# Row-sum inverse of cross-attention: from one VectorE reciprocal to ScalarE logarithm and exponential with a Newton step

### What does this kernel compute?

```python
x = layernorm(x + self_attention(x))            # 16 heads of 16, ALiBi bias, 2048 tokens
x = layernorm(x + cross_attention(x, ctx))      # below: 16 heads of 64, 1601 context rows
x = layernorm(x + ffn(x))                       # quantised, depthwise convolution, SiLU

# cross attention (x, cond, mask, Wq, Wkv, Wo, bo)
q = heads(x @ Wq) * DH ** (-0.5)
k, v = heads(cond @ Wkv)
dots = einsum('bhid,bhjd->bhij', q, k)
dots = where(mask, dots, -max)                  # key mask and a causal mask
attn = softmax(dots, axis=-1)                   # exp(dots - row max) / row sum
out  = einsum('bhij,bhjd->bhid', attn, v)
return out @ Wo + bo
```

### What does the change do?

The reciprocal of the row sums `s` is taken in another way. ScalarE computes the logarithm of the sums from PSUM and then `r = exp(-ln s)` in SBUF. VectorE makes one Newton step of it and multiplies with the output: `t = s * r`, `t = (t - 2) * r`, both written over the sums in PSUM, and `att = -t * o`. The PSUM bank is free (`aux_used`) after the third operation; before, it was free after the reciprocal. `total` starts from 1e-18 instead of 1e-35. One table set with both functions is loaded by hand at the kernel's start, and the Silu table at the start of the feed-forward block. The order of the items stays.

```diff
--- before.py
+++ after.py
@@ -259,7 +259,7 @@
 
             @block.scalar
             def _(act):
-                done = 0
+                act.preload_act_table_set("natural_log_exp_and_others")
                 for u, (kind, a, n) in enumerate(units):
                     if u in (2, 4, 6):
                         i = u // 2 - 1
@@ -979,7 +979,7 @@
     for n, (key, _) in enumerate(tiles):
         tiles_until[set_of[key[:3]]] = n + 1
     SRING, RING, SETS = 3, 3, 3
-    pieces_until = lambda p, c: sum(len(pieces(XQS[i % 2][1])) for i in range(2 * p + c + 1))
+    sums = [n for n, it in items if it[0] == "sum"]
     last_of = lambda kind, p, c: max(n for n, it in items if it[:3] == (kind, p, c)) + 1
     with ExitStack() as ctx:
         sb = lambda name, shape, dt: ctx.enter_context(nc.sbuf_tensor(name, shape, dt))
@@ -1013,7 +1013,9 @@
         shift_in = sem("shift_in")
         dense_out = sem("dense_out")
         rows_in = sem("rows_in")
-        normalised = sem("normalised")
+        inverse_guess = sem("inverse_guess")
+        ln_done = sem("ln_done")
+        newton = sem("newton")
         att_out = [sem(f"att_out{c}") for c in range(2)]
 
         s_ps = lambda n: m.psum[:, n % SRING, :]
@@ -1052,7 +1054,7 @@
 
                 def output(p, c):
                     q0, n = XQS[c]
-                    sp.wait_ge(normalised, pieces_until(p, c))
+                    sp.wait_ge(aux_used, last_of("sum", p, c))
                     sp.dma_start(d.att_x[p][:, q0:q0 + n], att[:, c, 0:n]).then_inc(att_out[c], 16)
 
                 projections_out(0)
@@ -1086,7 +1088,7 @@
                         if p:
                             pool.wait_ge(aux_ready, last_of("sum", p - 1, c))
 
-                        nc.gpsimd.memset(total[:, c, :, 0:n], 1e-35).then_inc(total_zero, 1)
+                        nc.gpsimd.memset(total[:, c, :, 0:n], 1e-18).then_inc(total_zero, 1)
                         pool.wait_ge(total_zero, s + 1)
                     else:
                         pool.wait_ge(sum_done, i)
@@ -1100,7 +1102,7 @@
                     n = XQS[c][1]
                     act.wait_ge(pv_done, sets_until(p, c))
                     if p:
-                        act.wait_ge(normalised, pieces_until(p - 1, c))
+                        act.wait_ge(aux_used, last_of("sum", p - 1, c))
                     nc.scalar.activation(o_sb[:, c, 0:n], o_ps[:, 0:n], ACT.Copy).then_inc(o_copied, 1)
 
                 def hi_part(n, it):
@@ -1114,6 +1116,21 @@
                     act.wait_ge(aux_ready, n + 1)
                     nc.scalar.activation(dense[:, i, q0:q0 + w], aux(n)[:, 0:w], ACT.Copy).then_inc(hi_done, 1)
 
+                def guess_inverse(n, it):
+
+
+
+                    if it[0] != "sum":
+                        return
+                    i, w = sums.index(n), pieces(XQS[it[2]][1])[it[3]][1]
+                    r = recip[:, i % 2, 0:w]
+                    if i >= 2:
+                        act.wait_ge(aux_used, sums[i - 2] + 1)
+                    act.wait_ge(aux_ready, n + 1)
+                    nc.scalar.activation(r, aux(n)[:, 0:w], ACT.Ln).then_inc(ln_done, 1)
+                    act.wait_ge(ln_done, i + 1)
+                    nc.scalar.activation(r, r, ACT.Exp, scale=-1.0).then_inc(inverse_guess, 1)
+
                 for x in head:
                     hi_part(*x)
                 for n, (key, _) in enumerate(tiles):
@@ -1128,14 +1145,18 @@
                                          scale=1.0 / XONE).then_inc(exp_done, 1)
                     if kt == 0 and h == 0 and hi == XQS[c][1] and (p or c):
                         copy_outputs((2 * p + c - 1) // 2, 1 - c)
+                    for x in after[key]:
+                        guess_inverse(*x)
                 copy_outputs(XP - 1, 1)
+                for x in tail:
+                    guess_inverse(*x)
 
             @block.vector
             def _(dve):
                 for c in range(2):
                     nc.vector.memset(mx[c][:], -3.0e38).then_inc(mx_preset, 1)
                 dve.wait_ge(mx_preset, 2)
-                his = norms = 0
+                his = 0
                 for n, it in items:
                     bank, p = aux(n), it[1]
                     dve.wait_ge(aux_ready, n + 1)
@@ -1179,15 +1200,20 @@
                     else:
                         c = it[2]
                         q0, w = pieces(XQS[c][1])[it[3]]
-                        norms += 1
-                        r = recip[:, norms % 2, 0:w]
-                        nc.vector.reciprocal(r, bank[:, 0:w]).then_inc(aux_used, 1)
+                        i = sums.index(n)
+                        r, total_ps = recip[:, i % 2, 0:w], bank[:, 0:w]
+                        dve.wait_ge(inverse_guess, i + 1)
+                        nc.vector.tensor_tensor(total_ps, total_ps, r, ALU.mult).then_inc(newton, 1)
+                        dve.wait_ge(newton, 2 * i + 1)
+                        nc.vector.scalar_tensor_tensor(out=total_ps, in0=total_ps, scalar=2.0, in1=r,
+                                                       op0=ALU.subtract, op1=ALU.mult).then_inc(newton, 1)
                         dve.wait_ge(o_copied, 2 * p + c + 1)
                         if it[3] == 0 and p:
                             dve.wait_ge(att_out[c], 16 * p)
-                        dve.wait_ge(aux_used, n + 1)
-                        nc.vector.tensor_tensor(att[:, c, q0:q0 + w], o_sb[:, c, q0:q0 + w], r,
-                                                ALU.mult).then_inc(normalised, 1)
+                        dve.wait_ge(newton, 2 * i + 2)
+                        nc.vector.scalar_tensor_tensor(out=att[:, c, q0:q0 + w], in0=total_ps, scalar=-1.0,
+                                                       in1=o_sb[:, c, q0:q0 + w], op0=ALU.mult,
+                                                       op1=ALU.mult).then_inc(aux_used, 1)
 
             @block.tensor
             def _(pe):
@@ -1645,6 +1671,7 @@
 
             @block.scalar
             def _(act):
+                act.preload_act_table(ACT.Silu)
                 def silu(mt):
                     act.wait_ge(tap2, mt + 1)
                     nc.scalar.activation(a[:, mt], a[:, mt], ACT.Silu).then_inc(silu_done, 1)
```

### What does the profiler show before the change?

The page is one execution under the profiler, slowest core; times in us unless marked ns, Lnnn a source line. Parts: engine busy times, 40 slices in busy tenths (PEclk is TensorE's granted clock), DMA queues, the critical chain, the costliest instruction groups (busy, mean ns, idle before and its releaser), DMA issues. The chain is left out here.

```text
span 1616.4 us, 22943 instructions
## 1 busy us (share of the span) xinstructions
PE 1268.1 (78%) x8402; PEld 602.9 (37%) x8402; DVE 1148.7 (71%) x2611; ACT 740.6 (46%) x1366; POOL 595.6 (37%) x285
## 2 busy tenths in 40 slices
PE   3789899999999767788889898989898885294234
PEld 2423233333333246434444444444444332172023
DVE  6588788788788057478676767778685751986777
ACT  2226677777777833112333243333333342316922
POOL 9100000000000003034756475656566696423634
PEclk9969999999999996888999899999999997596667
DMA  3550012031000032530403112131313001610001
GB/s 99 107 106 2 2 26 30 2 42 14 2 1 2 1 146 78 143 62 13 103 21 92 32 51 62 53 71 53 71 46 78 13 10 55 209 54 0 1 0 53
DMA packets 36615, 81.01 MB, mean 50 GB/s; under 512 B 5985, under 2 KB 16322, under 8 KB 36102
## 3 DMA queue, kind: packets, MB, share of 16 engines
q1 hardware_dynamic: 36310, 79.27, 18.8%
q0 software_dynamic: 192, 0.27, 0.2%
HBM read 51.33 MB, written 28.19 MB: 49 GB/s over the span
## 5 line engine op out<-in xcount | busy, mean ns | idle before, releaser
L1094 POOL TENSOR_TENSOR total<-total,xprobs 128x1410 f32<-128x1410 f32 (+12 forms) x160 | 398.0, 2488 | 287.8 <-ACT xprobs L1127 282.7
L1127 ACT ACTIVATE xprobs<-psum 128x193 f32<-128x193 f32 (+5 forms) x560 | 223.1, 428 | 441.6 <-PE psum L1268 220.5
L492 ACT ACTIVATE probs<-psum,c 128x512 f32<-128x512 f32 (+3 forms) x640 | 351.3, 624 | 153.2 <-PE psum L598 87.8
L1163 DVE CUSTOM_DVE_ANT_0 xjunk<-psum,contraction_rows 128x512 f16<-128x512 f32 (+3 forms) x448 | 239.7, 583 | 80.1 <-PE psum L1222 41.7
L519 DVE TENSOR_REDUCE mx<-psum 128x1 f32<-128x512 f32 x384 | 251.7, 685 | 50.1 <-PE psum L559 49.1
L559 PE MATMUL psum<-contraction_rows 128*128 128x512 f16 (+3 forms) x640 | 219.5, 363 | 12.3 <-PEq L184 8.6
L594 PE MATMUL psum<-contraction_rows 128*128 128x512 f16 (+3 forms) x640 | 211.4, 352 | 3.2 <-DMA contraction_rows<-shift_T_rows 3.2
L1249 PE MATMUL psum<-xprobs,v_st 128*64 128x193 f32 (+5 forms) x1120 | 188.8, 454 | 7.9 <-ACT xprobs L1127 7.6
L1217 PE MATMUL psum<-KHL,QHH 128*128 128x512 f16 (+3 forms) x448 | 149.7, 355 | 47.7 <-DVE xdense L1151 18.7
L1267 PE MATMUL psum<-QHH,KHL 128*128 128x193 f16 (+5 forms) x560 | 168.2, 306 | 2.6 <-ACT xprobs L1127 2.4
L1268 PE MATMUL psum<-contraction_rows,KM 128*128 128x193 f16 (+5 forms) x560 | 167.0, 303 | 0.0
(11 more groups left out here) (187 smaller groups left out, 1679.7 us busy)
## 6 DMA issues: line engine op xcount, KB each, us to landing
xdense_qk<-xdense SPq DMA_DIRECT2D x32, 400.2 KB, 4.0
contraction_rows<-dense_qk SPq DMA_DIRECT2D x32, 256.0 KB
QHH<-xdense_qk SPq DMA_DIRECT2D x16, 400.2 KB, 7.0
KHL<-xdense_qk SPq DMA_DIRECT2D x16, 400.2 KB, 6.9
at<-att_x SPq DMA_DIRECT2D x3, 2048.0 KB, 8.3
att_x<-att SPq DMA_DIRECT2D x8, 448.0 KB, 2.5
contraction_rows<-xdense_qk SPq DMA_DIRECT2D x8, 400.2 KB, 10.2
KM<-xdense_qk SPq DMA_DIRECT2D x8, 400.2 KB, 11.4
```

Source lines behind the costliest of these rows:

```text
L492: nc.scalar.activation(probs[:, i % SETS, j, q0:], s_ps(n)[:, q0:], ACT.Exp, bias=bias[:, kt - CT * c + CT * (NCH - 1), hh:hh + 1], scale= ...
L1094: nc.gpsimd.tensor_tensor(total[0:rows, c, :, q0:n], total[0:rows, c, :, q0:n], probs[0:rows, i % SETS, :, q0:n], ALU.add).then_inc(sum_do ...
L1127: nc.scalar.activation(probs[0:rows, i % SETS, h, lo:hi], s_ps(n)[0:rows, 0:hi - lo], ACT.Exp, scale=1.0 / XONE).then_inc(exp_done, 1)
L1163: nc.vector.tensor_tensor_reduce(out=junk[0:rows, n % RING, 0:keys], in0=bank[0:rows, 0:keys], in1=m.key_add[0:rows, k0:k0 + keys], scale= ...
```

### What were the times without the change?

| what | before |
|---|---|
| time, median of 3 runs | 1617.65 us (1616.86 to 1619.76) |
| span of the profiled execution | 1616.4 us |
| TensorE busy | 1268.1 us (78%) |
| VectorE busy | 1148.7 us (71%) |
| ScalarE busy | 740.6 us (46%) |
| GpSimd busy | 595.6 us (37%) |
| window of 920 to 1000 us: TensorE, VectorE, ScalarE, GpSimd busy | 71.16, 56.68, 27.04, 49.04 us |
| window of 1080 to 1160 us: the same | 69.90, 58.95, 28.33, 50.02 us |
| reciprocals of the sums | 32, from 740.2 to 1363.7 us |

### What was predicted before the run?

TensorE was taken as the cross-attention stage's bound, waiting mainly for VectorE and DMAs. Waits 15 us, stage end 2 and table load 1.3 summed to about 18 us less: 1600 us, between 1586 and 1611 us.

### What happened to the run time?

The edit saved 3.0% of the run time.

The changed kernel took 1569.04 us, the median of four runs (1567.94 to 1572.56); the kernel before took 1618.61 us beside it (1616.86 to 1619.76). The ratio is 0.9704 (95% interval 0.9687 to 0.9721): 49.6 us less. The spans of the two profiled executions are 1567.1 and 1616.4 us, 49.3 us apart.

The account below looks back on a forecast made before the run.

Parts of the forecast that it names:

- Where the stage is bound: Cross-attention stage: TensorE busy 70 to 71 us of every 80, waiting for little else than VectorE and DMAs.
- The prices of the operations: Cross-attention inverses: three VectorE operations at 0.69 us per 512 columns, ScalarE activations about 0.55 us; some 70 us leave VectorE.
- Why the product was slow: Multiplication of 512 columns on VectorE: 3.56 us while GpSimd added, 0.69 us with GpSimd idle or a PSUM operand.
- The part of the waits that comes back: TensorE's waits in cross-attention: some 35 us that the inverses may have caused, 15 us of them counted on.
- TensorE can win only what it waited: Cross-attention: TensorE's gain limited to its waits, 18.0 us for projections' low parts, 6.3 us for copied shifts, and smaller ones.
- The end of the stage and the table load: Cross-attention's end: last multiplication leaves about 2 us earlier; Silu table load of 1.28 us moves to an idle place.
- The other side: ScalarE, waiting in order for sums, delays exponentials: up to 32 us exposed, 1632 us in all; slower 0.04.

### Why the prediction missed the size

Faster was forecast, by about 18 us, to 1600 us with a range of 1586 to 1611 us. The kernel took 1569.04 us, 49.6 us less than before: outside the range. The main cause of the outcome is that VectorE, which works in program order, no longer sits for 8 to 11 us on each chunk's inverse and product: they took 150.0 us in all, and their replacement takes 55.7 us. TensorE therefore waits 30.6 us less in the cross-attention stage, from its first to its last score tile (idle 46.1 in place of 76.7 us), and with fewer and shorter gaps its clock is at the lower of its two levels for 20.8 us in place of 68.5 us, which takes another 19.3 us off matmuls that did not change (busy 562.8 in place of 582.1 us).

**Where the stage is bound: right.** TensorE was said to be the bound, waiting for little but VectorE and DMAs. Its waits for VectorE fell from 50.8 to 20.5 us, those for DMAs and for ScalarE stayed at 15 and 9.3 us.

**The prices of the operations: right, but not their sum.** Operations of 0.69 us for 512 columns were expected on VectorE, and 0.70, 0.70 and 0.69 us were measured; 0.55 us for each activation on ScalarE, and 0.50 and 0.54 us were measured on the mean. But VectorE's work was put at about 10 us in a turn afterwards and 70 us less in eight turns. By the same prices the three operations are 7 us in a turn, and VectorE was busy 90.9 us less.

**Why the product was slow: right, from a row that does not show it.** It was put down to GpSimd's work beside it. The operation of 0.69 us that was named as reading PSUM beside that work began at 967.96 us, when GpSimd was idle (its work had ended at 967.55 us and went on at 970.47 us). The rest bears the reading out. With both operands in SBUF it took 3.56 us in the kernel before, started at 974.98 us and ended at 978.54 us; GpSimd's adds beside it (start, us, names) were

```profile
970.47 7.51 POOL L1094 TENSOR_TENSOR total<-total,xprobs 128x1792 f32<-128x1792 f32 x2 [2.92 <-ACT xprobs L1127]
```

and ended at 977.98 us, so the product ended 0.56 us behind them. With one operand in PSUM it took 0.69 us beside the same work: in the changed kernel it began at 955.75 us, while GpSimd added from 951.75 to 959.28 us. The Trainium skill, "SBUF — State Buffer", section "Who interferes with whom", states that an instruction of VectorE with two SBUF inputs contends with one of GpSimd that reads SBUF, and that one with at most one SBUF input, outside certain faster modes, does not. The trace agrees, with 3.56 and 0.69 us. The run that moved only the product to PSUM took 1584.93 us against 1615.64, the run that replaced only the reciprocal 1592.44 us: 30.7 and 23.2 us, so both parts count, and their sum of 53.9 us is near the 49.6 us of the change. In both runs the bank of sums was also held until the product was done, and TensorE waited for it 9.2 and 15.8 us in place of 4.2, so neither is the price of its part alone.

**The part of the waits that comes back: mis-sized.** Some 35 us of waits were thought to come from the inverses and 15 us were counted on. 30.3 us came back. No reason was given for counting on less than half. New waits did not take the place of the old ones, and with the inverse left out altogether the stage took 611.1 us against 608.9, so the change had already taken the inverse off TensorE's path there.

**"TensorE can win only what it waited": this step failed.** It put the clock at nothing, and 19.3 us of the gain are TensorE's busy time. Before, TensorE mostly stopped twice in short order at the start of a turn, for a DMA and then for the projection's low part behind the products. Its timeline in one such turn (idle time before in brackets):

```profile
1066.30 0.22 PE L1217 MATMUL psum<-KHL,QHH 128*128 128x128 f16 x1 [2.35 <-DMA KM<-xdense_qk]
...
1069.18 0.39 PE L1217 MATMUL psum<-KHL,QHH 128*128 128x256 f16 x1 [2.33 <-DVE xdense L1151]
...
1070.57 2.40 PE L1249 MATMUL psum<-xprobs,v_st 128*64 128x256 f32 x8
```

In the changed kernel the same eight matmuls at the start of a turn, with the clock at 1.00:

```profile
962.73 1.30 PE L1275 MATMUL psum<-xprobs,v_st 128*64 128x256 f32 x8
```

The windows of another turn before, in which the stops were 3.42 us for the DMA and 1.01 us for the low part, show the clock (stretch, its length, busy us and count of PE, PEld, DVE, ACT and POOL, granted clock, DMA share, GB/s):

```profile
978.00:982.00 4.00, 0.58 (x8) 0.23 (x5) 3.90 (x3) 0.81 (x2) 2.87 (x1) 0.99 0.62 113
982.00:986.00 4.00, 2.99 (x19) 1.64 (x18) 2.80 (x11) 0.77 (x2) 0.01 (x1) 0.50 0.26 94
986.00:990.00 4.00, 4.00 (x22) 1.76 (x19) 1.13 (x4) 1.14 (x3) 0.34 (x1) 0.65 0.00 0
```

and the same place in the changed kernel:

```profile
960.00:964.00 4.00, 2.41 (x22) 1.40 (x23) 1.31 (x8) 1.03 (x3) 2.89 (x1) 1.00 0.32 95
964.00:968.00 4.00, 4.00 (x45) 2.90 (x44) 2.30 (x6) 1.26 (x3) 2.35 (x1) 1.00 0.01 2
```

Before, TensorE is busy for 0.58 of 4 us, and the next matmuls run at half clock until about 989 us. After, it stops once, for 1.94 us, and the clock stays at 1.00. The stage has six such turn starts. Before, the stops of 0.9 us or more came to 4.3 to 4.7 us in each, and the clock was slow for 6.8 us each time. After, they were 1.7 to 2.5 us in five and 4.8 us in one, and the clock was slow for 3.4 us in three of the six and not at all in the others. That is 30.6 of the 47.7 us of slow clock that went. The profile of before had this in plain sight: a granted clock of 0.94 and 0.96 in the windows of 920 to 1000 and of 1080 to 1160 us, where TensorE is busy nine tenths of the time. The run that put a delay of 5.6 us on VectorE back into the changed kernel ahead of the projection's cast, and changed nothing of TensorE's work, brought 7.9 us of waits for VectorE, 7.9 us more busy time of TensorE in the stage and 16.2 us in all, with the clock slow for 42.1 us. The Trainium skill, "TensorE: Matmul & The Clock Gate", section "HAM oscillation — how this bites in real kernels", prices slow stretches at half their length; by that the 47.7 us of slow clock that went are 23.9 us, an estimate from its rule, beside 19.3 us measured as busy time.

**The end of the stage and the table load: 1.8 of 3.3 us.** 2 us and 1.3 us were expected. From the last score tile to the last store 11.6 us became 10.1, 1.5 us less. From that store to the end 250.9 us became 250.6, so of the table load's 1.3 us at most 0.3 us can be seen. The load of 1.28 us now stands at 1417.98 us, at the start of the feed-forward block. No run moved it alone.

**The other side** was that ScalarE, waiting in order for the sums, would hold up the exponentials, by up to 32 us. TensorE's waits for ScalarE were 9.3 us before and 9.3 us after: nothing of it came.

### What carries over to other kernels?

An operation on an engine that works in program order delays whatever stands behind it, so look at what the bounding engine wants next from that engine rather than at the operation's own consumer. It is paid only as far as there is no slack: a delay of 5.6 us, put in seven times, cost 16.2 us in all. Before pricing a wait of TensorE, look at the granted clock right behind it: here the idle time that went or came took 0.6 to 0.8 of its length again in slower matmuls (19.3 us beside 30.6 in the change, 7.9 beside 9.5 with the delay). Where VectorE and GpSimd work side by side, compare the longest and the shortest of one VectorE operation of the same shape (3.60 and 0.69 us here). If both its operands lie in SBUF, one of them in PSUM may be the cheapest repair: alone it gave 30.7 of the 49.6 us. But look at when the bank then comes free.

### What was not expected of the hardware?

- The reciprocal of 512 columns takes 3.36 us on VectorE whether it writes to SBUF or over its source in PSUM (3.37 us), nearly five times a product of the same size at 0.69 us. Logarithm and exponential on ScalarE (0.60 and 0.63 us) and two operations of VectorE (0.70 us each) are shorter together.
- A single gap of TensorE of about 2 us may or may not be followed by the slow clock. In the changed kernel gaps of 1.74, 1.94 and 2.36 us were not, and gaps of 1.90 and 2.50 us were. In the kernel without an inverse gaps of 1.99 and 1.92 us were, for 3.4 us each. In the kernel with only the inverse replaced, all six gaps of 2.58 to 2.66 us were, and the clock also fell six times a few us behind a gap of 1.06 us, with no longer one near. Which one it will be was not settled by these runs. It may be why less work on VectorE did not shorten the stage any more (clock slow for 34.5 us without the inverse, 20.8 us with it).
